# Twenty-one matmuls that nobody reads, in front of TensorE's waits between two groups of a decoder layer

### What is the reference?

```
x = x + self_attention(layernorm(x))            # one head, rotary, causal
x = x + cross_attention(layernorm(x), ctx)      # 1601 context keys and 10 prefix keys for each batch
h = layernorm(x)
x = x + shared_ffn(h) + moe(h)                  # 64 experts, top 8, at most 160 tokens for each expert
```

### What does the change do?

A helper `busy` issues n float32 matmuls of 128 x 128 by 256 columns, from the identity and the weights into a PSUM bank whose content has been read; no instruction reads what they write. It is called in four places: at `enter` of the second group (10, bank 7), ahead of the values matmuls of the last batch's head (4, bank 7), and in the drain of the first group (1 in tile 18; 2 and 1 in each of tiles 19 and 20).

```diff
+            def busy(bank, n):
+                for _ in range(n):
+                    mm(ps[:, bank, 0:2 * P], ident, W[:, 0:2, :].rearrange("p a c -> p (a c)"), start=True, stop=True)
+
...
                 if lo <= 3 <= hi:
 
+                    if b == BATCHES + 2:
+
+                        pe.wait_ge(b_q2T, LATE + 2)
+                        busy(7, 4)
                     pe.wait_ge(a_prT, b - 2)
...
                 if lo <= 3 <= hi:
+                    if t == LATE:
+
+                        pe.wait_ge(b_exp, 2 * LATE - 1)
+                        busy(0, 1)
+                    if LATE < t < LATE + 3:
+
+                        pe.wait_ge(b_pTc, LATE)
+                        busy(4, 2)
                     wait(pe, b_x3n, t - 2)
                     wait(pe, b_rkd, t - 3)
...
                 if lo <= 3 <= hi:
+                    if LATE < t < LATE + 3:
+                        busy(4, 1)
                     wait(pe, b_x3T, t - 2)
...
                 pe.wait_ge(a_rope, 2 * b1)
+                if b1 == BATCHES:
+                    busy(7, 10)
```

### Where does the old version spend its time?

The page is one execution under the profiler, slowest core; times in us unless marked ns, Lnnn a source line. Parts: engine busy times, 40 slices in busy tenths (PEclk is TensorE's granted clock), DMA queues, the critical chain, the costliest instruction groups (busy, mean ns, idle before and its releaser), DMA issues.

```text
span 643.1 us, 12034 instructions
## 1 busy us (share of the span) xinstructions
PE 571.2 (89%) x3796; PEld 484.3 (75%) x3796; DVE 402.7 (63%) x1733; ACT 301.2 (47%) x810; POOL 407.6 (63%) x392
## 2 busy tenths in 40 slices
PE   4997999999997877999999799999999999999700
PEld 3885788788787774788788546679999999999700
DVE  3796688888886896688888653334344444444317
ACT  2654566666664553566666332214444444444300
POOL 3762137777777777747777777723767676777620
PEclk9999999999998997999999999999999999999955
DMA  8999146666554930244445001137999999999769
GB/s 245 306 211 184 58 129 189 191 191 190 161 155 141 320 103 7 59 120 118 118 117 215 0 18 35 33 101 219 273 304 284 299 295 296 296 290 292 177 173 362
DMA packets 99893, 116.99 MB, mean 182 GB/s; under 512 B 14225, under 2 KB 82130, under 8 KB 99832
## 3 DMA queue, kind: packets, MB, share of 16 engines
q1 hardware_dynamic: 76024, 102.98, 52.1%
q0 software_dynamic: 23808, 13.26, 12.4%
HBM read 84.25 MB, written 49.26 MB: 208 GB/s over the span
## 4 chain that ended last, share of the span: by engine, by line
PE 66%; POOL 11%; DVE 10%; issue 5%; DMA 4%; ACT 3%; SPq 0%; POOLq 0%; DVEq 0%
PE ps L816 16%; PE ps L685 13%; PE ps L711 12%; POOL slots L543 10%; PE ps L826 8%; PE ps L705 6%; PE ps L609 2%; PE ps L806 1%; PE ps L834 1%; DVE rsn L1017 1%; DMA out<-yr,tok 1%; PE ps L635 1%; DMA bo_all<-bo 1%; DVE x3T L1356 1%; DMA pT<-out 1%
## 5 line engine op out<-in xcount | busy, mean ns | idle before, releaser
L543 POOL DMA_INDIRECT slots<-rows,idx x256 | 251.0, 980 | 104.7 <-issue 76.2
L557 POOL DMA_INDIRECT out<-yr,tok x80 | 123.9, 1548 | 68.0 <-issue 33.6
L816 PE MATMUL ps<-xeT,EWT 128*128 128x160 f32 x768 | 115.0, 299 | 0.4 <-ACT xeT L975 0.4
L816 PEld LDWEIGHTS ps<-xeT,EWT 128*128 128x128 f32 x768 | 106.3, 190 | 0.6 <-ACT xeT L975 0.6
L685 PE MATMUL ps<-KT,q2T 128*128 128x512 f32 (+1 forms) x256 | 104.5, 532 | 0.0
L711 PE MATMUL ps<-V,pT 128*128 128x128 f32 (+1 forms) x832 | 99.1, 276 | 0.0
L711 PEld LDWEIGHTS ps<-V,pT 128*128 128x128 f32 (+1 forms) x832 | 96.4, 193 | 0.0
L1323 DVE TENSOR_TENSOR g<-sil,ps 128x480 f32<-128x480 f32 x64 | 41.9, 654 | 77.6 <-PE ps L816 60.3
L936 ACT ACTIVATE pT<-ps 128x512 f32<-128x512 f32 (+1 forms) x128 | 58.9, 515 | 25.0 <-PE ps L705 25.0
L685 PEld LDWEIGHTS ps<-KT,q2T 128*128 128x128 f32 x256 | 45.0, 195 | 32.9 <-issue 32.8
L954 ACT ACTIVATE pe<-ps,nmx 128x1024 f32<-128x1024 f32 x64 | 59.1, 928 | 15.3 <-DVE nmx L1241 14.7
(11 more groups left out here) (156 smaller groups left out, 914.2 us busy)
## 6 DMA issues: line engine op xcount, KB each, us to landing
EWT<-ew SPq DMA_DIRECT2D x64, 576.0 KB, 5.0
KT<-ctxT SPq DMA_DIRECT2D x16, 800.5 KB, 5.2
V<-ctxN SPq DMA_DIRECT2D x16, 768.0 KB
slots<-blank SPq DMA_DIRECT2D x2, 3860.0 KB, 33.9
er<-slots SPq DMA_DIRECT2D x16, 482.5 KB, 5.6
out<-zero SPq DMA_DIRECT2D x1, 6464.0 KB
slots<-rows,idx POOLq DMA_INDIRECT x256, 2.1
out<-pe SPq DMA_DIRECT2D x8, 256.0 KB, 2.2
```

Source lines behind the costliest of these rows:

```text
L543: pool.indirect_dma_start(slots, bass.IndirectOffsetOnAxis(ap=idx[:, r, k:k + 1], axis=0), rows[:, r, :], None, bounds_check=last_slot, oo ...
L557: pool.indirect_dma_start(out, bass.IndirectOffsetOnAxis(ap=tok4[:, q % YRING, c:c + 1], axis=0), yr[:, q % YRING, c, :], None, bounds_che ...
L816: last = mm(ps[:, bank + p, j * CAP:(j + 1) * CAP], EWT[:, e % WRING, f0 + j * P:f0 + (j + 1) * P], xeT[:, (e // 4) % 2, at:at + CAP], sta ...
```

### What were the times without the change?

| | before |
|---|---|
| time, median of 3 runs | 643.12 us (642.74 to 645.37) |
| the profiled execution's own time | 644.98 us |
| span in the profile | 643.1 us |
| mean granted PE clock | 0.959 |
| PE busy | 571.2 us (89%) |
| POOL busy | 407.6 us (63%) |
| share of the chain that ended last: PE, POOL, DVE | 66%, 11%, 10% |

### What was expected?

Between the groups PE was taken to be on the path, slowed by a clock that falls behind waits. 3.1 + 1.7 + 1.7 = 6.5 us, half counted: 643.1 - 3.2 = 639.9; predicted 639.8 us, between 636.5 and 643.4.

### Faster or slower?

About level: a run takes 0.49% less time than it did.

The changed kernel takes 641.21 us, median of 11 runs (640.12 to 642.91), beside 644.5 us for the kernel before on the same chips (median of 11 runs, 642.74 to 645.59). The ratio is 0.9951 with a 95% interval of 0.9940 to 0.9962: 0.49% faster, 3.2 us (2.4 to 3.9). The profiled execution of the changed kernel took 642.87 us, span 640.0; that of before 644.98 us, span 643.1. The 3.1 us between the spans agree with the ratio, and are what is followed through the traces here. The two times themselves are only 2.1 us apart, as 2.9 us of the changed execution's time lie outside its span and 1.9 of the other's.

The account below looks back on a forecast made before the run.

Parts of the forecast that it names:

- faster by over 0.5%: Whole kernel: the time falls by over 0.5%, chance 0.50, beside 0.46 for within 0.5% and 0.04 for slower.
- the path is PE at half clock behind waits: Between the groups: PE is on the path, its granted clock 0.56 and 0.58 behind waits; the change can bring only clock.
- 10 matmuls fill perhaps half of the 4.8 us: Wait for the first q2n: ten matmuls fill perhaps half of 4.76 us, leaving idle time as long as 2.50 us.
- one of the two stretches behind the waits may stay slow: Behind the q2n and last prT waits: one of the stretches at 0.56 and 0.58 clock may stay slow.
- Half of 6.5 us: Three low-clock stretches, 6.5 us in all: half counted, 3.2 us, all of which reaches the end.
- the way to a slower kernel: First q2 transpose: added matmuls at half clock outlast the wait, delaying it about 1 us, to 644; chance of slower 0.04.
- 3.1, 1.7 and 1.7 us in three stretches: Clock to regain: 3.1 us from 243 to 250, 1.7 from 256 to 260, 1.7 in the first group's drain, 196 to 204.
- the drain gives little: First group's drain, up to 1.7 us: one matmul fills little there, and VectorE, not PE, is close behind.
- all of what starts earlier reaches the end: Between the groups: what starts earlier reaches the end, as POOL stands still 7.07 us before the second group's first scatter.
- the 7 us that were thought possible: Second group's first scatter, and the experts behind the last one: can come up to 7 us earlier, not all counted on.

### Why was the prediction right, and where it was not?

The main cause of the 3.2 us: 10 matmuls keep TensorE at work in the one long wait between the groups, 4.8 us for the first normalized queries, and the work behind it runs at 2.4 GHz instead of 1.2. In the traces the granted clock behind that wait goes from 0.56 to 1.00, and the stretch from the first query transpose to the matmuls behind the next wait shrinks from 11.39 to 8.53 us. With these 10 matmuls alone the kernel took 640.97 us, a ratio of 0.9952 to the kernel before, as much as the whole change (0.9951). With 3 in their place, which left 3.4 us of the wait empty, the clock was 0.72 behind it and the ratio 0.9981, outside the interval of the whole change. The 10 are not the only way to a gain: without them, but with the 4 in front of the second wait and the 7 in the drain, the ratio was 0.9966.

The prediction counted on 3.2 us from the 643.12 it started from and said 639.8 us (its sum gives 639.9); the measured gain is 3.2 us, 0.49%. The outcome it thought likeliest, faster by over 0.5%, was missed by a hair, and the interval of the gain, 0.38 to 0.60%, spans that bound. Point by point:

- That the path is PE at half clock behind waits, and that the added matmuls can act by the clock alone: right, as above.
- That 10 matmuls fill perhaps half of the 4.8 us, so that one of the two stretches behind the waits may stay slow: wrong. They took 4.48 us and left 0.34, and both stretches were at full clock. This is the step that failed. Half of 6.5 us was counted for this reason, and the number came out for others: in that it is luck. The same size made the way to a slower kernel too cheap. At half clock the 10 would take twice the 4.48 us, an estimate of 9 us, and would delay the first query transpose by some 4 us, not by 1.
- That the low clock costs 3.1, 1.7 and 1.7 us in three stretches: as sizes the first two came out, 2.86 and 1.70 us shorter in the traces; behind the third, the drain, PE came to the first query transpose 0.97 us earlier. That they are separate terms was wrong. The second stretch, behind a wait of 2.5 us, followed the first: with the 10 alone that wait was as long and as empty as before, and in the one execution traced the matmuls behind it ran at full clock all the same. The 4 matmuls in it brought nothing that shows beside the 10 (0.9950 with both, 0.9952 with the 10), and something without them: 0.9966 with the 4 and the drain's 7, 0.9996 with the 7 alone.
- That the drain gives little, as VectorE is close behind: right in size. With its 7 matmuls alone the kernel took 643.26 us, a ratio of 0.9996. The reason is not shown. In that execution the drain was at full clock up to 212 us and the clock fell to 0.57 from 214 to 217.5; but in the execution with the 10 alone, and so with no matmul in the drain, it also fell there and not where it had fallen in the kernel before.
- That all of what starts earlier reaches the end: not quite. The two stretches together are 2.86 + 1.70 = 4.56 us shorter on PE, but the scatter of the second group's first rows follows the first query transpose only 37.71 - 34.19 = 3.52 us sooner; PE then waits 0.8 us for ScalarE's exp, which it had not done before. GpSimd stood still for 7.07 us before that scatter, and for 2.04 after, so it was no limit there; the scatter came 4.49 us earlier, within the 7 us that were thought possible.
- In the profiled execution of the change another part went in the second group's drain: the clock fell to 0.51 from 366 to 373 us, the matmuls of the shared expert there (16 records) took 2.95 us longer, and PE came to the first experts' rows 3.31 us earlier than before, though the last scatter was 4.74 us earlier. Six more matmuls in that drain kept its clock full and brought PE there another 1.45 us earlier in one execution, but the median did not move: 0.9960, with an interval of 0.9946 to 0.9973. That this loss sets the time of the change is therefore not shown.

What stays open is why the 7 matmuls of the drain, and the 6 of the second one, bring PE earlier to the experts in the profiled executions (1.3 us with the 7 alone) and not the timed median. The runs of one kernel lie some 3 us apart, also where all of them had nearly the same mean clock: with the 6 added, 639.75 to 643.05 us at 0.969 to 0.974. The traces show where a part of such a spread lies: in all eight profiled executions PE took 178.4 us from the first experts' rows to its last matmuls, but the span ended between 34.8 and 36.4 us behind these, in the last indirect DMAs and the final pass over the result, which no edit touched. What makes that part vary is open.

### What carries over to other kernels?

Where PE is on the path and waits long for another engine, look at the granted clock behind the wait, not only at the wait: here 4.8 us of idling cost 2.9 us more in the work that followed. Matmuls without a reader can buy that back if they fill enough of the wait: 4.48 of 4.8 us did here, 1.46 did not, and nothing between was run. Put them into the longest wait first and measure that alone, since here it gave as much as all four places together. The sum of half-clock stretches in one trace is not a sum of gains: stretches hang together, they lie elsewhere from one execution to the next, and a path that is shortened meets the next engine.

### What did the runs show of the hardware?

- Whether the clock falls behind a wait does not hang on that wait alone. Behind the same empty wait of 2.50 us it was 0.58 where the stretch ahead of it had been slow, and 1.00 where that had been fast (with the 10 alone). In the second drain it fell behind five waits of 0.27 to 0.84 us in the changed kernel, and stayed full behind five of 0.27 to 0.84 us in the kernel with 3 in place of the 10, and of 0.40 to 0.84 us in the kernel before.
- Where it falls differs between executions of kernels that are the same up to there: the first drain without added matmuls was slow from 196 to 204 and 208 to 212 us in the kernel before, and from 213 to 220 in the kernel with the 10 alone; with 3 in their place, which also come only behind that drain, it was slow from 196 to 204 and from 214 to 222. The Trainium skill, page "TensorE: Matmul & The Clock Gate", section "What's actually happening", says that the monitor's window runs freely and does not start with the kernel, so that the point of change varies from run to run; these traces agree in that it varies, here by more than 10 us.
- Ten float32 matmuls of 256 columns are 20 records and took 4.48 us at full clock, 0.224 us a record.
